# Two attention passes on eight cores: row fills, operand loads and value projections put at other places of the schedule

### Which function is being tuned?

```python
def reference(x):                       # x: (4, 2048, 256), 16 heads of 16 channels
    xn = layernorm(x)
    # 1. causal attention, values are xn itself, plus identity and causal-mean terms
    q, k = split(xn @ W_attn.T)
    att = softmax(where(tril, q @ k.T * 16 ** -0.5, -inf))
    y1 = (beta * att + alpha * Id - gamma * MC) @ xn_heads
    # 2. attention inside two classes of tokens
    q, k, v = split(xn @ W_qkv)
    sim = mean over heads of cos(q[token], q_guide)           # over all four batch rows
    sim = (sim - sim.min()) / (sim.max() - sim.min())
    pos = sim > 0.9
    # a query sees the keys of its own class and the first 5 (register) tokens;
    # register queries take the mean of both classes
    y2 = class_attention(q, k, v, pos) @ W_proj + b_proj
    return x + y1 + y2
```

### Which lines change?

- The constant rows of the second and third operand buffer are filled by transfers that GpSimd issues, as soon as the buffer's last reader among the similarity jobs is done; before, SyncE issued them after both similarity halves, and waited for all of them before the second group's load.
- The second group's keys are loaded when the first dots of the second phase are done, its queries after the norms.
- The third group's load moves from the third class split to behind the last store.
- The maxima rows of a unit go to `qt` in 4 transfers of two rows instead of 8 of one.
- The similarity jobs may run in two halves, with items between; most value jobs move in among and behind the class splits.
- The cost model of the search gets SyncE's issue time and one DMA queue (left out below), so the order of events differs also elsewhere.

```diff
-def load(sp, ops, n, parts, masks):
+def load(sp, ops, n, parts, masks, whiches=("k", "q"), places=(0, 1)):
...
-    for part, loaded in ((0, ops["main_loaded"][buf]), (1, ops["rest_loaded"][buf])):
-        for par in range(2):
-            for which, dst in (("k", kt), ("q", qt)):
+    for part in places:
+        loaded = ops[("main_loaded", "rest_loaded")[part]][buf]
+        for which in whiches:
+            dst = ops[which + "t"][buf]
+            for par in range(2):
...
 JOBS = (splits_of(CAUSAL)[:FIRST] + similarity_jobs(2) + VALUE_JOBS[:1] + similarity_jobs(3) + VALUE_JOBS[1:2]
-        + alternating(splits_of(CAUSAL)[FIRST:], VALUE_JOBS[2:]) + [("mean",)] + splits_of(CLASS))
-IN_HALVES = [job[0] in ("k", "q", "v") for job in JOBS]
+        + splits_of(CAUSAL)[FIRST:] + [("mean",)] + VALUE_JOBS[2:3] + splits_of(CLASS)[:4] + VALUE_JOBS[3:4]
+        + splits_of(CLASS)[4:8] + VALUE_JOBS[4:5] + splits_of(CLASS)[8:] + VALUE_JOBS[5:])
+IN_HALVES = [job[0] != "mean" for job in JOBS]
...
         _, blk, m = job
-        for k in range(KC):
+        for k in halves:
...
-    after = {SPLITS[FIRST - 1]: [("load", 0)], ("x", 11, 1): [("dots2",)], VALUE_JOBS[0]: [("norms2",)],
-             ("x", 15, 1): [("dots3",)], VALUE_JOBS[1]: [("norms3",), ("terms",), ("reuse",)],
...
-             SPLITS[CAUSAL_SPLITS + 2]: [("load", 2), ("classes",)], SPLITS[CAUSAL_SPLITS + 4]: [("key_classes",)],
-             SPLITS[CAUSAL_SPLITS + 5]: [("query_classes",)], SPLITS[-1]: [("flush",)]}
+    after = {SPLITS[FIRST - 1]: [("load", 0, "kq")], ("x", 11, 1): [("dots2",), ("fill", 1, "k"), ("load", 1, "k")],
+             VALUE_JOBS[0]: [("norms2",)], ("x", 15, 1): [("dots3",), ("fill", 2, "k")],
+             VALUE_JOBS[1]: [("norms3",), ("terms",), ("reuse",), ("fill", 1, "q"), ("load", 1, "q"), ("fill", 2, "q")],
...
+             SPLITS[CAUSAL_SPLITS + 5]: [("query_classes",)], SPLITS[-1]: [], ("v", 5): [("flush",), ("load", 2, "kq")]}
...
+        def fill_rows(engine, buf, which):
+
+            dst, src, n_t = (kt[buf], key_rows, T) if which == "k" else (qt[buf], query_rows, TQ)
+            for half in range(2):
+                beside = slice(HALF * half + MASK_ROW, HALF * (half + 1))
+                engine.dma_start(dst[beside, :, :], src[beside, :].unsqueeze(1)
+                                 .broadcast_to([HALF - MASK_ROW, HG, n_t])).then_inc(filled[buf, which], 16)
...
-                    for r in range(2):
-                        for par in range(2):
-                            for a in range(HG // 2):
-                                at, src = HALF * par + MAX_ROW + r, 16 * r + 8 * par + 4 * a
-                                sp.dma_start(qt[n % BUFS][at:at + 1, 2 * a, i * QB:(i + 1) * QB],
-                                             turned[src:src + 4, :]).then_inc(rows_in, 16)
+                    for par in range(2):
+                        for a in range(HG // 2):
+                            at, src = HALF * par + MAX_ROW, 8 * (2 * par + a)
+                            sp.dma_start(qt[n % BUFS][at:at + 2, 2 * a, i * QB:(i + 1) * QB],
+                                         turned[src:src + 8, :]).then_inc(rows_in, 16)
...
-                    set_rows(1)
-                    set_rows(2)
-                    sp.wait_ge(ops_set, 16 * 12)
-                    load(sp, ops, 1, parts, masks)
                 elif event[0] == "load":
 
-                    wait_stored(sp, spl, FIRST if event[1] == 0 else CAUSAL_SPLITS)
-                    if event[1] == 0:
-                        sp.wait_ge(ops_set, 16 * 4)
-                    load(sp, ops, event[1], parts, masks)
+                    n = event[1]
+                    if n == 1 and "k" in event[2]:
+                        sp.wait_ge(dots_done, 1)
+                    if n == 1 and "q" in event[2]:
+                        sp.wait_ge(norms_done, 2)
+                    if n != 1:
+                        wait_stored(sp, spl, FIRST if n == 0 else CAUSAL_SPLITS)
+                    if n == 2:
+                        sp.wait_ge(dots_done, 2)
+                    load(sp, ops, n, parts, masks, event[2])
...
+                    if first and n < BUFS:
+                        for which in "kq":
+                            pe.wait_ge(filled[n, which], 32)
                     if first:
                         pe.wait_ge(main_loaded[n % BUFS], main_loads(n))
...
+                elif event[0] == "fill":
+                    buf, which = event[1:]
+                    pool.wait_ge(dots_done, buf) if which == "k" else pool.wait_ge(norms_done, 2)
+                    fill_rows(pool, buf, which)
                 elif event[0] == "reuse":
-                    pool.wait_ge(dots_done, 2)
```

More of the change, by code:

```diff
@@ L493, in _ @@
                 ins_.then_inc(free[n % BANKS], 1)
-def load(sp, ops, n, parts, masks):
+def load(sp, ops, n, parts, masks, whiches=("k", "q"), places=(0, 1)):
     half, g, buf = n // GPB, n % GPB, n % BUFS
-    kt, qt = ops["kt"][buf], ops["qt"][buf]
     m, pair = divmod(g, GPB // KC)
     heads = slice(pair * HG // 2, (pair + 1) * HG // 2)
-    for part, loaded in ((0, ops["main_loaded"][buf]), (1, ops["rest_loaded"][buf])):
-        for par in range(2):
-            for which, dst in (("k", kt), ("q", qt)):
+    for part in places:
[3 more added lines that the diff above has]
+            for par in range(2):
                 for run in RUNS[which]:
@@ L508, in load @@
                                      run_parts(parts[which][half][m], run, par, heads)).then_inc(loaded, 16)
-            if half == CLASS and part == 0:
-                at = HALF * par + MASK_ROW
-                for dst, src, n_rows, n_t in ((kt, masks["k"], 2, T), (qt, masks["q"], 2 + OWN, TQ)):
+                if half == CLASS and part == 0:
+                    at, n_rows, n_t = HALF * par + MASK_ROW, *((2, T) if which == "k" else (2 + OWN, TQ))
                     sp.dma_start(of_part(dst[at:at + n_rows, :, :], 0),
-                                 src.unsqueeze(1).broadcast_to([n_rows, HG // 2, n_t])).then_inc(loaded, 16)
+                                 masks[which].unsqueeze(1).broadcast_to([n_rows, HG // 2, n_t])).then_inc(loaded, 16)
 def main_loads(n):
@@ L701 @@
 SWITCH, DRAIN, RELEASE = 0.105, 0.17, 0.05
-LOADING, TURNING, STORING = 9.0, 7.5, 3.1
 WIDTH_OF_SEARCH = 24
@@ L713 @@
     pool: float = 0.0
+    sync: float = 0.0
+    queue: float = 0.0
+    stored: tuple = ()
     tiling: int = FULL
@@ L756, in take_slots, with transfer, load_group @@
         return read
+    def transfer(self, ready, issue_us, us):
+        self.sync = max(self.sync, ready) + issue_us
+        self.queue = max(self.queue, self.sync) + us
+        return self.queue + 1.8
+    def load_group(self, n, whiches, *ready):
+        for which in whiches:
+            landed = self.transfer(max((0.0,) + ready), 1.8, 4.7 if which == "k" else 2.5)
+            if which == "q":
+                self.loaded = {**self.loaded, n: landed}
+        for which in whiches:
+            self.transfer(0.0, 0.9, 4.7 if which == "k" else 2.5)
     def bank_read(self, bank, at):
@@ L798, in attend_plan @@
     stream.append(("turn_max", turn))
-    after = {SPLITS[FIRST - 1]: [("load", 0)], ("x", 11, 1): [("dots2",)], VALUE_JOBS[0]: [("norms2",)],
-             ("x", 15, 1): [("dots3",)], VALUE_JOBS[1]: [("norms3",), ("terms",), ("reuse",)],
-             ("mean",): [("edges",)], SPLITS[CAUSAL_SPLITS]: [("ends",)], SPLITS[CAUSAL_SPLITS + 1]: [("spread",)],
-             SPLITS[CAUSAL_SPLITS + 2]: [("load", 2), ("classes",)], SPLITS[CAUSAL_SPLITS + 4]: [("key_classes",)],
-             SPLITS[CAUSAL_SPLITS + 5]: [("query_classes",)], SPLITS[-1]: [("flush",)]}
+    after = {SPLITS[FIRST - 1]: [("load", 0, "kq")], ("x", 11, 1): [("dots2",), ("fill", 1, "k"), ("load", 1, "k")],
+             VALUE_JOBS[0]: [("norms2",)], ("x", 15, 1): [("dots3",), ("fill", 2, "k")],
+             VALUE_JOBS[1]: [("norms3",), ("terms",), ("reuse",), ("fill", 1, "q"), ("load", 1, "q"), ("fill", 2, "q")],
+             ("mean",): [("edges",)], SPLITS[CAUSAL_SPLITS]: [("ends",)],
+             SPLITS[CAUSAL_SPLITS + 1]: [("spread",)],
+             SPLITS[CAUSAL_SPLITS + 2]: [("classes",)],
+             SPLITS[CAUSAL_SPLITS + 4]: [("key_classes",)],
+             SPLITS[CAUSAL_SPLITS + 5]: [("query_classes",)], SPLITS[-1]: [], ("v", 5): [("flush",), ("load", 2, "kq")]}
     main = []
@@ L853, in put_item @@
             read = pace.take_slots("turn_max", (u,), FULL, 0.06, 0.25, pace.packed + RELEASE)
-            pace.rows = {**pace.rows, u: read + TURNING}
+            pace.rows = {**pace.rows, u: pace.transfer(read, 2.6, 0.2) + 0.6}
         pace.items += 1
@@ L863, in put_job @@
             s, before = SPLIT_NUMBER[job], pace.low_made
-            room = before[-SPLIT_RING] + STORING if len(before) >= SPLIT_RING else 0.0
+            room = pace.stored[s - SPLIT_RING] if s >= SPLIT_RING else 0.0
             if s < DIRECT:
@@ L870, in put_job @@
```

(37 more changed lines are left out.)

### What does the profiler show before the change?

How to read it: one execution, slowest core, us unless ns; L and a number is a source line. 1 busy time by engine, 2 the same in 40 slices (tenths; PEclk the granted TensorE clock), 3 DMA queues, 4 the chain that set the end, 5 groups by cost and what they waited for, 6 DMA issues and landing times.

```text
span 809.2 us, 15660 instructions; the slowest of 8 cores (799.4 to 809.2 us)
## 1 busy us (share of the span) xinstructions
PE 744.9 (92%) x6464; PEld 259.2 (32%) x6464; DVE 621.3 (77%) x1152; ACT 472.4 (58%) x593; POOL 82.6 (10%) x77
## 2 busy tenths in 40 slices
PE   5799998878689999999899999999999999999997
PEld 2345434322233333433323223222322223222333
DVE  2975038849459889899899999999999999999012
ACT  1242322233647667677676677757677677767773
POOL 0562102244700000000000000000000000000000
PEclk9999899969879999999999999999999999999999
DMA  8744724848520070240702400070000000000000
GB/s 203 262 146 81 182 33 66 139 122 154 158 47 2 2 119 2 47 79 2 125 1 48 77 1 2 1 124 1 3 1 2 2 1 3 1 1 1 3 20 34
DMA packets 27168, 46.51 MB, mean 57 GB/s; under 512 B 6392, under 2 KB 17152, under 8 KB 26968
## 3 DMA queue, kind: packets, MB, share of 16 engines
q1 hardware_dynamic: 27096, 45.50, 26.5%
HBM read 32.48 MB, written 10.51 MB: 53 GB/s over the span
## 4 chain that ended last, share of the span: by engine, by line
PE 67%; DVE 8%; DMA 6%; SPq 4%; ACT 3%; issue 2%; POOL 1%; ACTq 0%; POOLq 0%; DVEq 0%
PE att_o_ps L1338 23%; PE att_score L1306 18%; PE att_slot L1239 13%; DVE att_part_max L1529 6%; PE att_score L606 4%; DMA k_parts<-prob 4%; ACT prob L1449 2%; SPq L507 1%; SPq L1133 1%; PE att_slot L1387 1%; PE att_slot L1397 1%; PE att_score L600 1%; SPq L1147 1%; DMA ops_qt<-att_turned 1%; PE att_slot L1264 1%
## 5 line engine op out<-in xcount | busy, mean ns | idle before, releaser
L1529 DVE TENSOR_REDUCE att_part_max<-att_slot 128x1 f32<-128x512 f32 (+1 forms) x832 | 505.6, 663 | 88.3 <-PE att_slot L1248 49.3
L1449 ACT ACTIVATE prob<-att_score 128x1024 f32<-128x1024 f32 (+1 forms) x452 | 396.1, 928 | 172.6 <-PE att_score L1306 138.6
L1306 PE MATMUL att_score<-ops_qt,ops_kt 60*128 60x512 bf16 (+7 forms) x1792 | 226.9, 360 | 11.2 <-ACT prob L1449 4.9
L1239 PE MATMUL att_slot<-ops_kt,ops_qt 58*128 58x512 bf16 (+1 forms) x832 | 160.1, 381 | 22.2 <-DVE att_part_max L1529 20.9
L1338 PE MATMUL att_o_ps<-prob,v_f 128*17 128x512 f32 x1024 | 134.9, 598 | 0.0
L1239 PEld LDWEIGHTS att_slot<-ops_kt,ops_qt 58*128 58x128 bf16 x832 | 40.2, 93 | 234.5 <-DVE att_part_max L1529 220.7
L1306 PEld LDWEIGHTS att_score<-ops_qt,ops_kt 60*128 60x128 bf16 (+1 forms) x1792 | 77.5, 95 | 102.1 <-ACT prob L1449 41.7
L1338 PE MATMUL att_o_ps<-prob,v_a 128*17 128x512 f32 (+3 forms) x768 | 82.2, 500 | 0.0
L332 PE MATMUL cls_bank<-ops_kt,w_p 128*128 128x512 f32 x64 | 32.6, 665 | 8.9 <-DMA ops_kt<-in_x_t 8.9
L606 PE MATMUL att_score<-ops_kt,w_p 128*128 128x512 f32 x64 | 32.1, 649 | 0.7 <-ACTq L1415 0.7
L678 POOL TENSOR_TENSOR prob<-prob 128x512 bf16<-128x512 f32 x24 | 27.9, 1165 | 24.9 <-ACT prob L673 24.9
(11 more groups left out here) (159 smaller groups left out, 456.5 us busy)
## 6 DMA issues: line engine op xcount, KB each, us to landing
ops_kt<-in_x_t SPq DMA_DIRECT2D x16, 512.0 KB, 7.9
k_parts<-prob SPq DMA_DIRECT2D x32, 192.0 KB, 3.3
ops_kt<-k_parts SPq DMA_DIRECT2D x16, 384.0 KB, 9.3
ops_kt<-k_parts SPq DMA_DIRECT2D x16, 256.0 KB
q_parts<-prob SPq DMA_DIRECT2D x16, 192.0 KB, 2.8
ops_qt<-q_parts SPq DMA_DIRECT2D x16, 192.0 KB, 10.4
prob<-in_x_own SPq DMA_DIRECT2D x1, 2048.0 KB, 17.3
ops_kt<-k_parts SPq DMA_DIRECT2D x16, 128.0 KB
```

The lines of the kernel that those rows point to most:

```text
L1239: mm = nc.tensor.matmul(slots[:, (k + par) % SLOTS, 0:w], qt[n % BUFS][rows, 2 * a, q0:q0 + P], kt[n % BUFS][rows, 2 * a, kb * QB:kb * QB ...
L1306: mm = nc.tensor.matmul(pair[:, par, lo:QB], kt[n % BUFS][rows, 2 * a + part, j * P:(j + 1) * P], qt[n % BUFS][rows, 2 * a + part, i * QB ...
L1449: nc.scalar.activation(prob[:, s % PRING, heads, lo:QB], score[:, banks, lo:QB], ACT.Exp, scale=SCALE).then_inc(exp_done, 1)
L1529: nc.vector.tensor_reduce(maxima[:, par, a, t, kb:kb + 1], slots[:, (k + par) % SLOTS, 0:w], AX.X, ALU.max).then_inc(slot_used, 1)
```

### How fast was the old version?

| | |
|---|---|
| runs | 809.28, 828.63, 877.34 us |
| profiled execution | 810.97 us |
| span of the profile shown (core 0, the slowest) | 809.2 us |
| spans of the 8 cores | 799.4 to 809.2 us |
| granted TensorE clock, mean by core | 0.970 to 0.982 |
| busy | PE 744.9 us (92%), DVE 621.3 (77%), ACT 472.4 (58%), POOL 82.6 (10%) |

### What did the forecast say?

The prediction took the projection jobs before the attention to be bound by the split ring. Removing 12 us of TensorE's idle time and 7 us of low-clock cost made 19 us off 809: about 790 us, range 776 to 813.

### Faster or slower?

Faster: a run takes 3.7% less time than it did.

| | before | after |
|---|---|---|
| undisturbed runs | 806.57, 809.28 us | 775.48, 779.1 us |
| median of all 4 runs | 818.95 us | 788.24 us |
| span of the profile (slowest core) | 809.2 us | 773.7 us |
| spans of the 8 cores | 799.4 to 809.2 us | 770.4 to 773.7 us |
| PE busy, and span less busy | 744.9, 64.3 us | 732.8, 40.9 us |

The ratio of undisturbed runs is 0.9634, 95% interval 0.9549 to 0.9719: about 30 us less, where 19 had been forecast. In some executions two or more cores show a lower granted clock (about 0.955, or 0.83 to 0.86) and end 15 us or more later; undisturbed runs, on which the ratios rest, are those without them, and the median of all takes in every run.

What follows compares the result with a forecast made beforehand.

Steps and rivals of the forecast that it cites:

- Stores held back in SyncE's queue bound the splits: Projection jobs before the attention: ScalarE refills a split buffer only once its content is stored; it waited 23.1 us for key stores.
- The third group's load was named as one of the holdups: Projections: this load takes SyncE's queue from 187.63 to 193.32 us, and its data shares the DMA engines with the stores.
- The fills on another queue and earlier: Projections: fills from 131.25 us, their wait and the second group's load held the next store until 153.38, 22 us; moving them relieves this.
- GpSimd and ScalarE were then to set the pace of the splits: Projections after the change: the splits should be set by GpSimd and ScalarE; no size given.
- value jobs and items would fill TensorE's gaps: Projections after the change: value jobs and items fill TensorE's gaps while its work stays; no separate size given.
- 12 of 21 us idle and 7 of 10.9 us of low clock were to go: TensorE from 160 to 240 us: 12 of 21 us idle and 7 of 10.9 us lost to low clock go, 19 us.
- a drain to the last store must remain: End of the projections: some of TensorE's 21 us idle has to stay until the last store, so only 12 go.
- The later stage was to stay: The stage after the projections, with TensorE and VectorE both nearly full, was to stay; no saving was counted there.
- The transfers that GpSimd issues were to slow its subtractions in the worst case: Projections: slow transfers hold up GpSimd's subtractions, splits start late and TensorE's clock stays low longer; 12 us more, 821 us.

### Why was the prediction right in its direction, and too small by a third?

The main cause of the 30 us is that TensorE stood idle during the projections and ran at a lower clock around its idle times, and that two things ended most of this. From 69 us to the probability step that waits for the last stores it was idle for 26.0 of 161 us before and for 7.8 of 135 us after, and its busy time there fell from 134.9 to 126.7 us as the granted clock rose from 0.91 to 0.97. That is 26 of the 35.5 us between the two profiled executions; the other 9 lie in the attention behind it. One of the two things is the relief of SyncE's queue: put alone into the kernel before, it gave 21 us (ratio 0.973), and TensorE's idle time in the projections fell from 25.9 to 13.2 us in the mean of eight cores. The other is the new order of jobs, above all its list, which puts value jobs among and behind the class splits: with the queue work as before, the new order alone gave about 15 us (0.9817, interval 0.9739 to 0.9895), half of it in the projections, where 23.8 us of idle time stayed, and half in the attention behind them. Together they give 30 us; that this is less than 36 lies within the intervals of the ratios. Of the range of 776 to 813 us around the forecast of 790, the 775.48 and 779.1 us measured stand at the lower edge, the first just outside it.

- **Stores held back in SyncE's queue bound the splits: right.** In the trace before, the first store after the similarity norms was issued at 153.38 us behind fills, a wait and a load that had begun at 131.25 us, and it then took 10.74 us to release ScalarE; another took 11.16 us behind the third group's load, while one with no load ahead took 2.72 us. ScalarE's wait for key stores fell from 23.1 to 2.3 us. With the old queue work put back into the new kernel one wait grew to 20.3 us, and TensorE was busy for only 6.8 of 25 us around it. The Trainium skill, "DMA: Bandwidth & Descriptors", section "Queues, rings and completion order", says that each DMA engine consumes the descriptors of a queue's ring in order, and that a transfer's semaphore increment lands only after every earlier write of that engine; by that a store issued behind a load on the same queue is reported done only when the load's data is written, and the durations above agree.
- **The third group's load was named as one of the holdups: it held stores up, but cost no time that shows.** With this load alone put back among the stores the kernel took 771.97 and 774.31 us, no more than the changed kernel's 775.48 and 779.1. ScalarE again waited 12.3 us for stores, but TensorE was idle for only 5.8 of 68 us, since it had value jobs and items to do. The row of a long wait on ScalarE was read as lost time without asking what TensorE, which bounds the stage, did meanwhile. In the old order, with fewer jobs for TensorE there, this load was not moved by itself. The second group's load does count, with about 6 us when it was put back whole behind the norms.
- **The fills on another queue and earlier: right that the relief helps, but the other queue is not what counts.** With the fills at the new places of the list but issued by SyncE, the six cores at the higher clock took 767.8 to 773.8 us, against 770.4 to 773.7 us with GpSimd issuing them. Between 99 and 124 us SyncE had nothing else to issue, and the fills of the query rows cost nothing that shows even between the norms and the first store. By difference, the rest of the old queue's cost, some 9 of 15 us, lies with the late fills of the key rows and with the wait for all fills ahead of the load, which took 5.0 us in the kernel before; no run took these apart. The Trainium skill, "Trainium Kernel Development and Optimization", section "Key Constraints", says that transfers of all issuing engines run on the same 16 DMA engines, and that issuing from several saves only the issue time; these cores agree.
- **GpSimd and ScalarE were then to set the pace of the splits: wrong.** From 130 to 200 us after the change the chain of waits holds no GpSimd work, and of ScalarE only its last pieces, from 197.97 us on. It runs through TensorE's projections and VectorE's work. That value jobs and items would fill TensorE's gaps was right.
- **12 of 21 us idle and 7 of 10.9 us of low clock were to go, as a drain to the last store must remain: the idle time is the term that was mis-sized here.** In the projections 18.2 us of idle time and 8.2 us of busy time went. With the queue work alone 12.7 and 6.0 us went (mean of eight cores), which is what the sum had said; what it lacked is the share of the new order. The drain did not remain. In 20 us around the last store TensorE was busy for 15.2 us at a clock of 0.74 before, and for 18.8 us at full clock after. With the old job list and everything else changed it was 15.2 us at 0.82, and the kernel took 784.7 to 787.2 us (0.9732). The diff showed the value jobs behind the last split; the prediction counted them as fillers and yet kept the drain.
- **The later stage was to stay: wrong, a term put at nothing.** From the probability step that waits for the last stores on, the time fell from 579.3 to 570.2 us, with TensorE idle for 19.5 instead of 25.2 us. In the mean of eight cores it was 577.6 us before, 574.6 with the new queue work alone, 568.7 with the new order alone and 569.3 after, so most of this comes with the order. Which part of the order does it stays open. The missing 6 us of idle time and these 9 us are nearly all that the forecast of 19 lacks of the 35.5 us between the two executions.
- **The transfers that GpSimd issues were to slow its subtractions in the worst case: not seen.** Its longest fills took 2.03 us for four issues, and its first subtraction after the norms began at 132.5 us, earlier than the 135.4 us of before.

### What carries over to other kernels?

When transfers share one in-order queue, ask of each what stands behind it: the fill and the load that nobody needs yet hold up the store that frees a buffer. Then ask whether the bounding engine has other work during that wait; if it has, the wait may cost nothing (12.3 us of waits here showed no loss); if it has not, either shorten the wait or move independent jobs there, which here gave about 21 and 15 us by themselves. Keep jobs with no consumer nearby (here the value projections) for the drain at the end of a pipelined stage.

### What was not expected of the hardware?

The clock that idle time takes away was about a third of the gain: TensorE's busy time over the whole kernel fell by 12.1 us (744.9 to 732.8) of the 35.5 us between the two profiled executions. In the new order with the old queue work TensorE was busy for 6.8 of 25 us, and its mean granted clock in that stretch was 0.64; between 160 and 180 us of the kernel before it was 0.72 with 12.4 of 20 us busy. The matmuls at L600 in the chain of the kernel before took 1.06 us for four where TensorE was kept busy (124.84 us) and 2.08 us right after it had stood idle for 6.7 us (165.54 us), close to the ratio of the two clock levels, 2.4 and 1.2 GHz.
